# Tail weights as two transfers of 64 rows, and another order of work at the turns of an axial-attention network

## The edit

- `load_split` and the loads of W1's tail issue two DMAs of 64 rows, one for each copy, in place of one with a broadcast. The counts of awaited DMAs follow (`QKV_DMAS` 8 to 12, `WM_DMAS` 8 to 10).
- ACT's `load_weights` stands behind the copies of the values, ahead of exp and of `out_copy_time`.
- Turn from time to space. Step 16: DVE does residual, statistics, `turn_time` and `normalise` ahead of the first `max_sub`; the second half of the scores goes to step 17, behind the query/key product. Step 17: its softmax goes with it; PE does the scores of the new group ahead of `turn_weights`. Step 18: `out_copy_space` goes ahead of gelu. Step 19: the scores of the new group come first.
- Turn from space to time. Where a new time group's values follow an older group (`v_last`), PE makes them behind weights times values, and ACT copies the older output first. Step 32: `turn_weights` of the second half ahead of `turn_end`. Steps 33 to 35: `turn_time` and `normal_time` ahead of the normalisations.
- ACT calls for a table by an activation of one column into a spare tile (`table_of`): for gelu in each step with an MLP row ahead of gelu's wait, for exp behind gelu's step or, in steps 33 and 34, behind `qk_copy`. Each call waits for the one before it of the same function.

```diff
-        self.ahead = k == GROUPS + 3
+        self.first_s, self.second_s = k == GROUPS, k == GROUPS + 1
+        self.first_mlp, self.first_down = k == GROUPS + 2, k == GROUPS + 3
+        self.v_last = self.v_soon and self.new_t and self.new.c < 5 and (self.old_s or self.old2_t)
+        self.v_soon = self.v_soon and not self.v_last
...
-            queue.dma_start(tails[:, at:at + hi - lo], w[name][bass.ds(l, 1), P:D, lo:hi].to_broadcast([GT, TAIL, hi - lo]))\
-                 .then_inc(done, 16)
+            for t in range(GT):
+                queue.dma_start(tails[tail(t), at:at + hi - lo], wide(name, l, P, D, lo, hi)).then_inc(done, 16)
...
             def step(s):                                  (PE)
-                if s.ahead:
+                if s.first_down:
+                    scores_space(s.now, 0)
                     turn_weights(s.old, 0, None)
...
+                if s.second_s:
+                    scores_space(s.old, 1)
                 if s.proj and not s.mlp:
                     out_projection_time(s.proj)
-                if s.old_s and not s.mlp:
-
+                if s.second_s:
                     weights_v_time(s.old2)
+                if s.now_s and not s.first_down:
+                    scores_space(s.now, 0)
+                if s.second_s:
                     turn_weights(s.old, 0, None)
-                if s.now_s:
-                    scores_space(s.now, 0)
...
                 if s.old2_t and not s.old_s:
                     weights_v_time(s.old2)
+                if s.v_last:
+                    v_main(s.new, True)
+                    v_tail(s.new)
...
                 if s.mlp:
                     turn_mlp(s.mlp)
+                if s.closing and s.old_s:
+                    turn_weights(s.old, 1, None)
                 if s.mlp and s.end:
                     turn_end(s.end, s.new, s.closing)
                 if s.closing:
                     if s.old_s:
-                        turn_weights(s.old, 1, None)
                         weights_v_space(s.old, 1)
...
-                if s.now_s:
+                if s.now_s and not s.first_s:
                     scores_space(s.now, 1)
...
             def step(s):                                  (DVE)
+                if s.old_t and s.end:
+                    turn_time(s.old)
+                if s.second_s:
+                    max_sub(s.old, 1, 1)
                 if s.mlp:
                     residual("s", s.mlp)
                     stats("2", s.mlp)
-                if s.old_s and s.exp_behind(s.k - 1):
+                if s.first_mlp:
                     sum_inverse(s.old, 1, 1, rs_s[1])
                     normal_space(s.old, 1)
...
-                if s.old_t and s.now_s:
-                    max_sub(s.now, 0, 1)
                 if s.proj and not s.mlp:
                     residual("t", s.proj)
                     stats("s", s.proj)
-                if s.old_t:
+                if s.second_s:
+                    sum_inverse(s.old, 1, 1, rs_s[1])
+                    normal_space(s.old, 1)
+                if s.old_t and not s.end:
                     turn_time(s.old)
-                if s.proj and s.now_t:
+                if s.proj and (s.now_t or s.first_s):
                     normalise("s", s.proj)
-                if s.now and not (s.old_t and s.now_s):
+                if s.now:
                     max_sub(s.now, 0, 2 if s.now_t else 1)
...
-                if s.proj and s.now_s:
+                if s.proj and s.now_s and not s.first_s:
                     normalise("s", s.proj)
...
-                    if not s.mlp:
+                    if s.second_s:
                         max_sub(s.now, 1, 1)
```

ACT's `load_weights`, the new `table_of`, and `step`:

```diff
-                    act.dma_start(w1_tail[:, lo:lo + FFW // 2],
-                                  w["W1"][bass.ds(l, 1), P:D, lo:lo + FFW // 2].to_broadcast([GT, TAIL, FFW // 2]))\
-                       .then_inc(s_wm, 16)
+                    for t in range(GT):
+                        act.dma_start(w1_tail[tail(t), lo:lo + FFW // 2], wide("W1", l, P, D, lo, lo + FFW // 2))\
+                           .then_inc(s_wm, 16)
...
+            def table_of(function, n):
+                if n is not None:
+                    act.wait_ge(s_table[function], n + 1)
+                    apart(act)
+                act.activation(spare[function][:, :], mhalf[:, 0:1], functions[function]).then_inc(s_table[function], 1)
...
             def step(s):                                  (ACT)
-                if s.old_s and s.exp_behind(s.k - 1):
+                if s.first_mlp:
                     exp(s.old, 1, 1)
...
-                if s.old_s and not s.mlp:
+                if s.new and s.k in (2 * GROUPS + 1, 2 * GROUPS + 2):
+                    table_of("exp", s.l * GROUPS + s.k - GROUPS - 3)
+                if s.second_s:
+                    exp(s.old, 1, 1)
                     out_copy_time(s.old2)
                     weights_copy(s.old, 0)
...
-                if s.new and (s.new.apart or s.v_soon):
+                if s.v_last and s.old2_t:
+                    out_copy_time(s.old2)
+                if s.new and (s.new.apart or s.v_soon or s.v_last):
                     v_copy(s.new)
+                if s.now_t:
+                    load_weights(s)
...
-                if s.now_t:
-                    load_weights(s)
...
                 if s.mlp:
+                    table_of("gelu", s.mlp.N)
+                if s.first_mlp:
+                    out_copy_space(s.old, 1)
+                if s.mlp:
                     gelu(s.mlp, s.closing)
-                if s.old_s and not s.closing:
+                if s.old_s and not s.closing and not s.first_mlp:
                     out_copy_space(s.old, 1)
                 if s.v_late:
                     v_copy(s.new)
+                if s.mlp and s.now_s and s.new:
+                    table_of("exp", s.mlp.N)
...
             def step(s):                                  (POOL)
+                if s.old_t and s.end:
+                    normal_time(s.old)
                 if s.end:
                     inverse_std("t", s.end)
                 if s.mlp:
                     inverse_std("2", s.mlp)
-                if s.old_t:
+                if s.old_t and not s.end:
                     normal_time(s.old)
```

More of the change, by code:

```diff
@@ L257, in build @@
         mhalf = sb("mhalf", [P, NORM_GROUPS])
+        spare = {f: sb(f"spare_{f}", [P, 1]) for f in ("exp", "gelu")}
         mask = sb("mask", [P, QUAD])
@@ L286, in build @@
         s_centred = sem("groupnorm_centred")
+        s_table = {f: sem(f"{f}_table_wanted") for f in ("exp", "gelu")}
         s_gnmm = sem("groupnorm_sums")
@@ L311, in build @@
         s_xres, s_fin, s_out = sem("input_reloaded"), sem("result_ready"), sem("out_written")
-        QKV_DMAS = 8
-        WT_DMAS, WB_DMAS, WM_DMAS = QKV_DMAS, QKV_DMAS + 5, 8
+        QKV_DMAS = 12
+        WT_DMAS, WB_DMAS, WM_DMAS = QKV_DMAS, QKV_DMAS + 5, 10
         STAGE_DMAS = 3
@@ L740, in step @@
                     turn_space(s.prev_proj)
-                if s.old_s and s.mlp and not s.ahead:
+                if s.old_s and s.mlp and not s.first_down:
                     turn_weights(s.old, 0, s.end_row)
@@ L1183, in load_weights @@
                     act.dma_start(b2[:, :], w["b2"][bass.ds(l, 1), :].to_broadcast([P, D])).then_inc(s_wm, 16)
+            functions = {"exp": ACT.Exp, "gelu": ACT.Gelu_apprx_tanh}
+            def table_of(function, n):
[3 more added lines that the diff above has]
+                act.activation(spare[function][:, :], mhalf[:, 0:1], functions[function]).then_inc(s_table[function], 1)
             def step(s):
@@ L1210, in step @@
                     exp(s.now, 0, 2)
-                if s.old2_t and not s.old_s:
+                if s.old2_t and not s.old_s and not s.v_last:
                     out_copy_time(s.old2)
-                if s.now_t:
-                    load_weights(s)
                 if s.old_s and s.closing:
@@ L1248, in _ @@
             act.wait_ge(s_b1, 16)
+            for function in ("gelu", "exp"):
+                table_of(function, None)
             all_layers(act, step)
```

2 lines of the change are left out of this document (1 added, 1 removed).

## The program it belongs to

```python
def block(h, p):
    x = _layer_norm(h, lts, ltb)
    h = h + _axial_attn(x, wq_t, wk_t, wv_t, wo_t, bot, 'time')
    x = _layer_norm(h, lss, lsb)
    h = h + _axial_attn(x, wq_s, wk_s, wv_s, wo_s, bos, 'space')
    x = _layer_norm(h, l2s, l2b)
    ff = jax.nn.gelu(x @ w1 + bb1) @ w2 + bb2
    return (h + ff, None)
...
x = x + _L0_conv_ref(_gn(x), L0_conv_Wq_t, L0_conv_Wk_t, L0_conv_Wv_t, L0_conv_Wo_t, L0_conv_bo_t, L0_conv_Wq_s,
...
```

## Baseline

| | us |
|---|---|
| median of 3 runs | 1938.29 (1934.58 to 1941.97) |
| profiled execution | 1935.2 |
| its span, first to last instruction | 1933.5 |
| PE busy | 1736.9 (90%) |
| DVE busy | 1265.1 (65%) |
| ACT busy | 1203.2 (62%) |
| POOL busy | 732.0 (38%) |
| mean granted clock of PE | 0.964 |

### One profiled run, no edit

How to read it: one execution, slowest core, us unless ns; L and a number is a source line. 1 busy time by engine, 2 the same in 40 slices (tenths; PEclk the granted TensorE clock), 3 DMA queues, 4 the chain that set the end, 5 groups by cost and what they waited for, 6 DMA issues and landing times.

```text
span 1933.5 us, 57783 instructions
## 1 busy us (share of the span) xinstructions
PE 1736.9 (90%) x21952; PEld 1516.9 (78%) x21952; DVE 1265.1 (65%) x2664; ACT 1203.2 (62%) x3076; POOL 732.0 (38%) x1372
## 2 busy tenths in 40 slices
PE   5678899999977889999987789999998898999996
PEld 3567689998866769999876678898987676898986
DVE  4655877777454677777644477777764577767661
ACT  2455567777644567777744456777764565777771
POOL 4555432323235633232334552323233663323220
PEclk9699999999998999999999999999999999999998
DMA  4124200000013310000002330000001343001000
GB/s 94 30 79 116 63 18 13 18 7 9 26 40 99 101 38 18 12 18 2 27 20 61 99 91 21 18 13 13 9 26 26 96 114 94 18 13 38 22 10 17
DMA packets 88187, 79.65 MB, mean 41 GB/s; under 512 B 21336, under 2 KB 79712, under 8 KB 87904
## 3 DMA queue, kind: packets, MB, share of 16 engines
q1 hardware_dynamic: 81032, 69.35, 13.0%
q10 hardware_dynamic: 6872, 6.49, 1.2%
HBM read 18.13 MB, written 3.15 MB: 11 GB/s over the span
## 4 chain that ended last, share of the span: by engine, by line
PE 71%; DVE 8%; DMA 6%; ACT 5%; issue 5%; SPq 4%; POOL 1%; DVEq 0%; ACTq 0%; POOLq 0%
PE ps L730 14%; PE ps L713 9%; PE ps L672 9%; PE ps L556 6%; DMA ptt<-p 5%; PE ps L719 5%; PE ps L609 5%; PE ps L562 4%; PE ps L631 4%; SPq L369 4%; PE ps L664 4%; PE ps L645 3%; PE ps L575 3%; PE ps L501 2%; PE ps L580 1%
## 5 line engine op out<-in xcount | busy, mean ns | idle before, releaser
L1309 POOL TENSOR_SCALAR kbd<-k,mask 128x256 f32<-128x256 f32 (+1 forms) x1024 | 416.5, 428 | 230.8 <-ACT q L1095 230.7
L730 PE MATMUL ps<-w,gt 128*128 128x192 f32 x1536 | 275.6, 338 | 8.8 <-ACT ot_all L1137 6.8
L730 PEld LDWEIGHTS ps<-w,gt 128*128 128x128 f32 x1536 | 257.5, 196 | 14.9 <-issue 7.7
L945 DVE TENSOR_REDUCE sm<-p 128x12 f32<-128x768 f32 (+1 forms) x192 | 182.3, 949 | 123.5 <-ACT p L1119 123.5
L910 DVE TENSOR_TENSOR h<-h,ps 128x384 f32<-128x384 f32 x192 | 105.8, 551 | 231.2 <-PE ps L730 178.3
L926 DVE TENSOR_REDUCE mx<-ps 128x12 f32<-128x768 f32 (+1 forms) x192 | 182.0, 948 | 84.6 <-PE ps L609 79.2
L1300 POOL TENSOR_TENSOR rstd_t<-ve_t,mhalf 128x2 f32<-128x2 f32 x64 | 45.0, 703 | 490.8 <-DVE ve_t L879 490.8
L1119 ACT ACTIVATE p<-p 128x768 f32<-128x768 f32 x192 | 156.4, 839 | 78.6 <-DVE p L937 77.8
L937 DVE TENSOR_TENSOR p<-ps,mx 128x768 f32<-128x768 f32 x192 | 183.9, 958 | 20.5 <-DVE mx L926 1.3
L713 PEld LDWEIGHTS ps<-x,w 128*128 128x128 f32 x1536 | 176.7, 192 | 21.5 <-issue 16.5
L713 PE MATMUL ps<-x,w 128*128 128x128 f32 x1536 | 187.6, 279 | 0.0
(11 more groups left out here) (98 smaller groups left out, 3471.8 us busy)
## 6 DMA issues: line engine op xcount, KB each, us to landing
ptt<-p SPq DMA_DIRECT2D x256, 96.0 KB
ostage<-ot_all SPq DMA_DIRECT2D x64, 256.0 KB, 2.5
stage<-xt_all SPq DMA_DIRECT2D x64, 128.0 KB, 2.0
stage<-xt_all SPq DMA_DIRECT2D x128, 32.0 KB, 1.9
w<-in_L_conv_W ACTq DMA_DIRECT2D x20, 192.0 KB
h<-in_x SPq DMA_DIRECT2D x8, 384.0 KB, 6.0
xt_all<-in_x SPq DMA_DIRECT2D x1, 3072.0 KB, 12.8
out<-h SPq DMA_DIRECT2D x16, 192.0 KB, 2.0
```

The lines of the kernel that those rows point to most:

```text
L730: mm = pe.matmul(bank(O0, t * D, (t + 1) * D), gt[g.u][:, m, t * P:(t + 1) * P], w2[:, m, :], start=(m == 0), stop=(m == MT - 1))
L945: dve.tensor_reduce(sm[:, 0:heads], pr[g.u][t][:, :].rearrange("p (h k) -> p h k", h=heads), AX.X, ALU.add).then_inc(sum_done, inc)
L1309: ins = pool.tensor_scalar(kb[:, j, :], k[:, :], mask[:, j:j + 1], 0.0, ALU.mult, ALU.add)
```

## Timing with the edit

The edit saved 4.1% of the run time.

The changed kernel takes 1856.39 us (median of 4 runs, 1853.96 to 1859.95) against 1936.43 for the kernel before beside it: ratio 0.9587, 95% interval 0.9555 to 0.9620. The profiled execution has a span of 1852.2 us against 1933.5, so 81.3 us went. Page, part 1, of the changed kernel, beside the earlier trace rows: PE has 25 us less of busy time for the same 21952 matmuls, at a mean granted clock of 0.98 instead of 0.964, so this is time at the lower clock that is gone; ACT has 30 us more.

What follows compares the result with a forecast made beforehand. PE, busy 90% of the span, was taken as the bound, with gains only where it waits. 27.2 + 20.7 + 30.9 + 1.4 = 80.2 us off the profiled 1935.2 gave 1855.0; expected median 1858, range 1842 to 1886.

Steps and rivals of the forecast that it cites:

- A: Steps 7 and 8 of a layer: splitting W1's slow broadcast tail transfer wins 27.2 us; bounds nothing and 31.
- waits 1 us or less: Sign that A is right: the attention product (L664) in steps 7 and 8 waits no longer than this.
- B: Turn from time to space, steps 16 to 19: new order wins 20.7 us in four layers; bounds 1 and 8.2 a layer.
- each is shorter than the waits of 2.8 that precede the low clock now: Argument against rival (1): the six waits of 0.3 to 1 us in the forecast's own schedule are shorter.
- no half clock at step 17: Sign that B is right: PE does not fall to half clock in step 17; 63 us a layer.
- rival (1): Step 17's DVE chain eats B's gain and PE falls to half clock: 20 us less, 1879; 0.18 with another rival.
- C: Turn from space to the next layer's time half, steps 32 to 35: 30.9 us won in three turns; bounds 10 and 40.
- half-clock stretches in new places: Sign that the forecast is wrong: PE at half clock in stretches where it was not before.
- the 3.72 unchanged: In C's first turn, PE's 3.72 us wait at the loop's end, on nothing the profile names, was to stay.
- Table calls: MLP steps: two one-column ACT activations, 0.25 us taken, hidden by 4.9 us to spare; steady steps get no shorter.
- Rival (5): ACT becomes the bound in the 56 steps with an MLP, making the kernel slower than before: 1950; chance 0.04.
- The rest: Outside A, B and C: the opening, steps 2 and 3, wins 1.4 us; the last layer's end and steady steps nothing.

Runs made afterwards that it cites:

- the last kernel of the study: Changed kernel with its loop written out, plus step 17's main value product moved behind turning the first old weights: 1848.40 us, ratio 0.9526 to before.
- the kernel with the max first: Changed kernel with `ptt` issued from two queues and, in time steps without projection, DVE's max ahead of turning old weights: 1858.01 us, ratio 0.9573 to before.

## Afterwards

### Why the prediction held, and where it missed

**The total**: 1858 forecast, 1856.39 measured, inside 1842 to 1886. That it is so near is partly luck: in the profiled executions the four stretches that were forecast to win brought 75.9 us and not 80.2, and the others, put at nothing, brought 5.4.

**A**, 27.2: 28.4 in steps 7 and 8. The mechanism and the price (a main half's steps) hold, shown by two kernels that do it alone. The sign "waits 1 us or less" held in seven of the eight steps, with 1.19 in step 8 of layer 1; the pairs take 12.5 to 14.7 us, two of them less than the 14 to 15 named. The upper bound's extra for the earlier call was not needed: the place is worth nothing.

**B**, 20.7: 17.7. The step that failed is "each is shorter than the waits of 2.8 that precede the low clock now", on which "no half clock at step 17" rested. At full clock the layers 2 and 4 won 5.0 each, against 5.2 a layer forecast: the schedule by hand held (in layer 2, 2.5 in steps 16 and 17 and 2.5 in steps 18 and 19, forecast 2.1 and 3.1). In layers 1 and 3 the clock fell behind waits of which none is over 0.98, and 1.2 and 1.5 us went. That part of rival (1) came true, at 2.7 us instead of 20.

**C**, 30.9: 29.5. The waits of steps 32 to 34 came out as the schedule by hand had them: in the first turn PE idles 1.4, 2.0 and 3.3 us less there, forecast 1.4, 2.1 and 3.4. What failed is again the clock: steps 33 of the first two turns fell to 0.91, 1.7 us each, where I had counted the half clock as gone. In the first turn it had been at full clock before, so this is one of the "half-clock stretches in new places" that I had named as a sign of being wrong. Without it C would have won 32.9, 2 more than forecast. These 2 us come from the loop's end: "the 3.72 unchanged" missed, the waits there fell from 3.72 and 3.69 to 2.50 and 2.02, 2.9 less. Why they fell stays open; the run with the loop written out shows that what is left is the loop's. The sum for the first turn was off too: the four steps as written add up to between 7.4 and 8.0 us, not 8.4.

**Table calls**: 0.25 us for the activation of one column was near (0.20), the 4.9 us of slack hid it (ACT 92.0 of 118.5 in six steps, 88.96 before), and steady steps stayed at 19.75. The two loads more than before come from the two calls in the opening. Rival (5) is out.

**The rest.** The opening's 1.4 is hardly seen: from the first query/key matmul to step 4 it is 0.6 less (51.53 to 50.89). The end of the last layer, "nothing" in the forecast, shows 2.6 us less, and I don't count it as won: the kernel with the order of time to space alone, whose code for this end is the old one, has 78.8 there, and the last kernel of the study, with the changed code, 81.5. It was 82.9 without the calls, and 82.8 in the kernel with the max first, which has them.

### What to carry to other kernels

Look at what a queue moves in a short window, not at the size of the transfer, to find one that a broadcast holds back; split it by copies. Before an engine's idle time is filled, follow the transfer that starts at its end: what looks like slack may be another loop's cover, and PE that arrives earlier may only wait for VectorE a step later. Book what the clock gives back as a range with two ends, and compare stretches with equal idle time before a difference of a few us is given a cause.

### What was not expected of the hardware

- The same sequence, with starts and waits equal to 0.03 us over 37 us, leads to 1.2 GHz in one layer and to 2.4 in the next (1.39 and 0.85 us for the same six transposes).
- Issues of one form do not take one time: 0.6 to 1.3 us each with two queues at once, 0.6 to 0.8 from one queue (steps 5 to 12 of layer 2, kernel with the max first and changed kernel).
- A loop of three iterations cost some 3 us each time it went round, with 7 packets of instructions in the 5 us around it; the program written out fetched no more of them in all (85 and 175 packets on the two queues, 102 and 182 with the loop).
